# Routed experts: the weight splits of a block in three coarse steps, in another order

## What was changed

The high halves are written in two pieces of 1408 columns (gate/up) and one of 1536 (down) instead of four and three. VectorE subtracts gate/up pieces 0 and 1 in one operation, piece 2 in another, and the whole down half in a third; GpSimd keeps piece 3 alone. On VectorE the low half of the transposed hidden tile now comes ahead of the weights, and the product comes between the two gate/up operations; on ScalarE the silu comes between the two gate/up copies. `ahead` and `behind` read the block's expert number from SBUF for use in two steps.

```diff
--- before.py
+++ after.py
@@ -1270,11 +1270,28 @@
                     return 0
                 return self.eng.value_load(block_expert[0:1, bass.ds(m, 1)], min_val=self.least, max_val=E - 1)
 
-        def gu_raw(e, c):
-            return raw[0][:, bass.ds(e, 1), c].rearrange("p e n -> p (e n)")
-
-        def d_raw(e, j):
-            return raw[1][:, bass.ds(e, 1), j].rearrange("p e n -> p (e n)")
+            def ahead(self, m, u):
+
+                value = self(m)
+                if u == 0:
+                    self.odd = value
+                return value
+
+            def behind(self, m, u):
+
+                return self(m) if u == 0 else self.odd
+
+        def gu_raw(e, c0, c1):
+            return raw[0][:, bass.ds(e, 1), c0:c1].rearrange("p e c n -> p (e c n)")
+
+        def d_raw(e):
+            return raw[1][:, bass.ds(e, 1)].rearrange("p e j n -> p (e j n)")
+
+        def gu_part(w, c0, c1):
+            return w[:, c0:c1].rearrange("p c n -> p (c n)")
+
+        def d_all(w):
+            return w[:].rearrange("p j n -> p (j n)")
 
         @block.sync
         def _(sp):
@@ -1343,8 +1360,12 @@
                     pe.wait_ge(s_gate, n + 1)
                     pe.wait_ge(s_h, n + 1)
                 for c in pieces:
-                    if streamed:
-                        pe.wait_ge(s_gulo[c % 2], 2 * n + c // 2 + 1)
+                    if streamed and c == 0:
+                        pe.wait_ge(s_gulo[0], 2 * n + 1)
+                    if streamed and c == 2:
+                        pe.wait_ge(s_gulo[0], 2 * n + 2)
+                    if streamed and c == 3:
+                        pe.wait_ge(s_gulo[1], n + 1)
                     for k in range(2):
                         f = slice(k * F, (k + 1) * F)
                         mm = matmul3(pe, gu_ps[:, u, k, 0:F], xT[:, u, c, :], xT_lo[:, u, c, :], gu_hi[:, c, f],
@@ -1367,8 +1388,8 @@
                 pe.wait_ge(s_hTl, n + 2)
                 pe.wait_ge(s_y, n + 1)
                 for j in range(FC):
-                    if streamed:
-                        pe.wait_ge(s_dlo, FC * n + j + 1)
+                    if streamed and j == 0:
+                        pe.wait_ge(s_dlo, n + 1)
                     mm = matmul3(pe, y_ps[:, u, :], hT[:, j, :], hT_lo[:, j, :], d_hi[:, j, :], d_lo[:, j, :],
                                  j == 0, j == FC - 1)
                     if streamed:
@@ -1423,18 +1444,18 @@
                 act.wait_ge(s_h, n + 1)
                 act.activation(act_gate[:, u], gu_ps[:, u, 0, 0:F], ACT.Silu).then_inc(s_gate, 1)
 
-            def gu_high(m, c, e):
+            def gu_high(m, half, e):
 
                 if not isinstance(m, int) or m >= 1:
-                    act.wait_ge(s_gu_used, KC * (m - 1) + c + 1)
-                act.activation(gu_hi[:, c], gu_raw(e, c), ACT.Copy).then_inc(s_guhi, 1)
+                    act.wait_ge(s_gu_used, KC * (m - 1) + 2 * half + 2)
+                act.activation(gu_part(gu_hi, 2 * half, 2 * half + 2), gu_raw(e, 2 * half, 2 * half + 2),
+                               ACT.Copy).then_inc(s_guhi, 1)
 
             def d_high(m, e):
 
-                for j in range(FC):
-                    if not isinstance(m, int) or m >= 1:
-                        act.wait_ge(s_d_used, FC * (m - 1) + j + 1)
-                    act.activation(d_hi[:, j], d_raw(e, j), ACT.Copy).then_inc(s_dhi, 1)
+                if not isinstance(m, int) or m >= 1:
+                    act.wait_ge(s_d_used, FC * m)
+                act.activation(d_all(d_hi), d_raw(e), ACT.Copy).then_inc(s_dhi, 1)
 
             def hidden_copy(n):
                 act.wait_ge(s_ht, n + 3)
@@ -1448,17 +1469,15 @@
                     if left >= 2:
                         if left == 2:
                             act.wait_ge(next_loaded, 64)
-                        e = expert(n + 2)
-                        gu_high(n + 2, 0, e)
-                        gu_high(n + 2, 1, e)
+                        e_gu = expert.ahead(n + 2, u)
+                        gu_high(n + 2, 0, e_gu)
                     hidden_copy(n)
                     if left >= 3:
                         rows_copy(n + 2, u)
                     if left >= 2:
-                        gu_high(n + 2, 2, e)
-                        gu_high(n + 2, 3, e)
                         silu(n + 1, 1 - u)
-                    d_high(n + 1, expert(n + 1))
+                        gu_high(n + 2, 1, e_gu)
+                    d_high(n + 1, expert.behind(n + 1, u))
                 else:
                     hidden_copy(n)
                     if left >= 3:
@@ -1472,11 +1491,11 @@
             if streamed:
                 act.wait_ge(loaded, 48 * E)
                 e0, e1 = expert(0), expert(1)
-                for c in range(KC):
-                    gu_high(0, c, e0)
+                for half in range(2):
+                    gu_high(0, half, e0)
                 rows_copy(1, 1)
-                for c in range(KC):
-                    gu_high(1, c, e1)
+                for half in range(2):
+                    gu_high(1, half, e1)
                 silu(0, 0)
                 d_high(0, e0)
             else:
@@ -1497,18 +1516,17 @@
                 dve.wait_ge(s_ht, n + 1)
                 dve.tensor_tensor(hidden[:, u], act_gate[:, u], gu_ps[:, u, 1, 0:F], ALU.mult).then_inc(s_h, 1)
 
-            def gu_low(m, c, e):
-
-                dve.wait_ge(s_guhi, KC * m + c + 1)
-                dve.tensor_tensor(gu_lo[:, c], gu_raw(e, c), gu_hi[:, c].bitcast(F32), ALU.subtract).then_inc(
-                    s_gulo[0], 1)
+            def gu_low(m, half, e):
+
+                c0, c1 = (0, 2) if half == 0 else (2, 3)
+                dve.wait_ge(s_guhi, 2 * m + half + 1)
+                dve.tensor_tensor(gu_part(gu_lo, c0, c1), gu_raw(e, c0, c1), gu_part(gu_hi, c0, c1).bitcast(F32),
+                                  ALU.subtract).then_inc(s_gulo[0], 1)
 
             def d_low(m, e):
 
-                for j in range(FC):
-                    dve.wait_ge(s_dhi, FC * m + j + 1)
-                    dve.tensor_tensor(d_lo[:, j], d_raw(e, j), d_hi[:, j].bitcast(F32), ALU.subtract).then_inc(
-                        s_dlo, 1)
+                dve.wait_ge(s_dhi, m + 1)
+                dve.tensor_tensor(d_all(d_lo), d_raw(e), d_all(d_hi).bitcast(F32), ALU.subtract).then_inc(s_dlo, 1)
 
             def gathered(m, par, i):
 
@@ -1535,19 +1553,19 @@
                     dve.tensor_tensor(y[:, u], res[:, u], y_ps[:, u], ALU.add).then_inc(s_y, 1)
 
             def step(n, u, i, left):
-                if streamed and left >= 2:
-                    e = expert(n + 2)
-                    gu_low(n + 2, 0, e)
                 dve.wait_ge(s_hT, n + 2)
                 dve.tensor_tensor(hT_lo[:], ht_ps[:], hT[:].bitcast(F32), ALU.subtract).then_inc(s_hTl, 1)
+                if streamed and left >= 2:
+                    e_gu = expert.ahead(n + 2, u)
+                    gu_low(n + 2, 0, e_gu)
                 if left >= 3:
                     rows_low(n + 2, u)
-                if streamed and left >= 2:
-                    gu_low(n + 2, 2, e)
                 if left >= 2:
                     product(n + 1, 1 - u)
+                if streamed and left >= 2:
+                    gu_low(n + 2, 1, e_gu)
                 if streamed:
-                    d_low(n + 1, expert(n + 1))
+                    d_low(n + 1, expert.behind(n + 1, u))
                 result(n, u, i)
             dve.sem_inc(s_xTl, 1)
             dve.sem_inc(s_hTl, 1)
@@ -1560,10 +1578,10 @@
             if streamed:
                 e0, e1 = expert(0), expert(1)
                 gu_low(0, 0, e0)
-                gu_low(0, 2, e0)
+                gu_low(0, 1, e0)
                 rows_low(1, 1)
                 gu_low(1, 0, e1)
-                gu_low(1, 2, e1)
+                gu_low(1, 1, e1)
                 product(0, 0)
                 d_low(0, e0)
             else:
@@ -1596,10 +1614,9 @@
             def gu_low(m):
 
                 e = expert(m)
-                for c in range(1, KC, 2):
-                    pool.wait_ge(s_guhi, KC * m + c + 1)
-                    pool.tensor_tensor(gu_lo[:, c], gu_raw(e, c), gu_hi[:, c].bitcast(F32), ALU.subtract).then_inc(
-                        s_gulo[1], 1)
+                pool.wait_ge(s_guhi, 2 * m + 2)
+                pool.tensor_tensor(gu_part(gu_lo, 3, 4), gu_raw(e, 3, 4), gu_part(gu_hi, 3, 4).bitcast(F32),
+                                   ALU.subtract).then_inc(s_gulo[1], 1)
 
             def step(n, u, i, left):
                 if left >= 2:
```

## The program it belongs to

```python
h1 = jnp.einsum('nc,eic->eni', xf, w1)
h2 = jnp.einsum('nc,eic->eni', xf, w2)
h = jax.nn.silu(h1) * h2
eo = jnp.einsum('eni,eci->enc', h, w3)
y = jnp.einsum('enc,ne->nc', eo, comb)
```

## Baseline

| what | value |
|---|---|
| time before, median of 3 runs | 2093.07 us (2088.61 to 2094.67) |
| span of the profiled execution | 2093.3 us |
| busy over the span | TensorE 88%, VectorE 62%, ScalarE 41%, GpSimd 35% |
| expert stream of layer 0, 640 to 680 us: busy of 40 us | TensorE 37.05, VectorE 37.86, ScalarE 33.27, GpSimd 21.30 |
| expert stream of layer 1, 1750 to 1800 us: busy of 50 us | TensorE 47.05, VectorE 47.73, ScalarE 42.01, GpSimd 27.20 |
| granted TensorE clock in both stretches | 1.00 |

### Profiler output for the unedited kernel

How to read it: one execution, slowest core, us unless ns; L and a number is a source line. 1 busy time by engine, 2 the same in 40 slices (tenths; PEclk the granted TensorE clock), 3 DMA queues, 4 the chain that set the end, 5 groups by cost and what they waited for, 6 DMA issues and landing times. The chain is left out here.

```text
span 2093.3 us, 32467 instructions
## 1 busy us (share of the span) xinstructions
PE 1836.7 (88%) x9426; PEld 1567.4 (75%) x9426; DVE 1294.0 (62%) x1896; ACT 848.8 (41%) x1304; POOL 730.3 (35%) x488
## 2 busy tenths in 40 slices
PE   7679999499799998895968999999959889999798
PEld 5457777388688887894646888888748788888798
DVE  2267676533699999453646554555343389999755
ACT  1133322122588887221224232323112178888521
POOL 0033332322355554220006353434242145555322
PEclk9989999699899999997999999999969999999999
DMA  8843451289322321467772313130049812232255
GB/s 287 261 154 144 175 182 64 87 296 321 130 71 70 132 70 65 144 198 277 209 226 81 111 36 111 36 114 25 21 160 315 316 54 70 89 119 74 71 178 174
DMA packets 175678, 299.22 MB, mean 143 GB/s; under 512 B 15234, under 2 KB 67074, under 8 KB 173314
## 3 DMA queue, kind: packets, MB, share of 16 engines
q1 hardware_dynamic: 131458, 248.13, 35.1%
q0 software_dynamic: 10368, 33.56, 5.0%
q10 hardware_dynamic: 33792, 16.78, 2.8%
HBM read 183.86 MB, written 114.56 MB: 143 GB/s over the span
## 5 line engine op out<-in xcount | busy, mean ns | idle before, releaser
L1601 POOL TENSOR_TENSOR m_gu_lo<-m0w_gu,m_gu_hi 128x704 fp32r<-128x704 f32 x80 | 155.1, 1939 | 156.0 <-ACT m_gu_hi L1430 155.9
L1601 POOL TENSOR_TENSOR m_gu_lo<-m1w_gu,m_gu_hi 128x704 fp32r<-128x704 f32 x80 | 154.0, 1925 | 157.5 <-ACT m_gu_hi L1430 157.5
L1430 ACT ACTIVATE m_gu_hi<-m1w_gu 128x704 fp32r (+1 forms) x160 | 126.3, 793 | 31.4 <-PE m1e_gu_ps L99 27.3
L1430 ACT ACTIVATE m_gu_hi<-m0w_gu 128x704 fp32r (+1 forms) x160 | 126.2, 793 | 30.6 <-PE m0e_gu_ps L99 26.1
L1583 POOL DMA_INDIRECT sorted_rows<-m_src,m_slot x64 | 61.9, 968 | 156.6 <-DMA m_src<-xn 133.3
L97 PE MATMUL t_s_ps<-t_a_hi,t_x_hi 128*128 128x512 f32 x256 | 107.5, 420 | 7.5 <-DVE t_z L846 5.4
L1503 DVE TENSOR_TENSOR m_gu_lo<-m0w_gu,m_gu_hi 128x704 fp32r<-128x704 f32 x80 | 106.8, 1335 | 6.9 <-ACT m_gu_hi L1430 6.8
L1503 DVE TENSOR_TENSOR m_gu_lo<-m1w_gu,m_gu_hi 128x704 fp32r<-128x704 f32 x80 | 106.0, 1326 | 7.9 <-ACT m_gu_hi L1430 7.9
L97 PE MATMUL t_q_ps<-t_wq_hi,t_x_hi 128*128 128x512 f32 x256 | 102.7, 401 | 5.8 <-ACT t_qsq L713 4.1
L97 PE MATMUL t_o_ps<-t_v_hi,t_p_hi 128*128 128x512 f32 x256 | 105.3, 411 | 2.3 <-DVE logits L877 1.9
L97 PE MATMUL m1e_gu_ps<-m_gu_hi,m1e_xT 128*128 128x352 f32 x312 | 105.1, 337 | 0.6 <-DVE m_gu_lo L1503 0.6
(11 more groups left out here) (350 smaller groups left out, 5325.0 us busy)
## 6 DMA issues: line engine op xcount, KB each, us to landing
expert_rows<-m_y SPq DMA_DIRECT2D x78, 256.0 KB, 2.0
v<-p_v_st SPq DMA_DIRECT2D x64, 256.0 KB, 4.1
a<-p_a_st ACTq DMA_DIRECT2D x64, 256.0 KB, 5.6
a_raw<-a SPq DMA_DIRECT2D x32, 512.0 KB, 6.4
v_raw<-v SPq DMA_DIRECT2D x32, 512.0 KB, 8.9
m_src<-xn SPq DMA_DIRECT2D x64, 256.0 KB, 4.6
m_res<-x SPq DMA_DIRECT2D x64, 256.0 KB, 6.2
m0w_gu<-in_gu SPq DMA_DIRECT2D x9, 1408.0 KB, 7.9
```

The lines of the kernel that those rows point to most:

```text
L1430: act.activation(gu_hi[:, c], gu_raw(e, c), ACT.Copy).then_inc(s_guhi, 1)
L1601: pool.tensor_tensor(gu_lo[:, c], gu_raw(e, c), gu_hi[:, c].bitcast(F32), ALU.subtract).then_inc(s_gulo[1], 1)
```

## On the chip

The kernel now needs 1.1% more time.

| | median us | range | runs |
|---|---|---|---|
| before | 2092.68 | 2088.61 to 2094.67 | 4 |
| changed | 2117.78 | 2108.04 to 2119.92 | 4 |

The ratio is 1.0108, 95% interval 1.0083 to 1.0132: 25 us slower by the medians, where 16 us faster was forecast.

The account below looks back on a forecast made before the run. VectorE was taken to set the pace in the expert streams at about 7.1 us a block; 14 us gained there plus perhaps 2 us from fewer instructions and register reads gave 2077 us, range 2060 to 2095 us.

Parts of the forecast that it names:

- a VectorE that is full: Expert streams, rival theory in the experiments: VectorE's operations, with 0.8 us of its last gate/up piece waiting for GpSimd, set the pace.
- the wait aimed at: Expert streams: TensorE's down product waits for the hidden tile's low half, 45.8 us in all; the change removes most.
- VectorE then sets the pace, about 7.1 us a block: Expert streams: VectorE's third piece and GpSimd wait give about 7.1 us a block; 78 x 0.18 = 14 us gained.
- fewer register reads add perhaps 2 us: Expert streams: fewer instructions and register reads gain perhaps 2 us beyond the 14 us.
- GpSimd's hold on VectorE: Expert streams: GpSimd's remaining piece mostly starts first, so 0.9 to 1.3 us of VectorE's wait stays in each block.
- The forecast's own way to a slower time: Expert streams: GpSimd's full 1.7 us precedes VectorE's last piece; 7.4 us or more a block, about 2102 us; slower: 0.14.
- TensorE's bound of 6.7 us: Expert streams: without the down product's wait for the hidden tile's low half, a block would take about 6.7 us.

## Looking back

### Why the prediction was wrong

**The main cause.** The change made each block of the expert streams a closed ring through TensorE, ScalarE and VectorE, 7.4 to 7.6 us long where a block took 7.3 before, and one link of the ring is VectorE's read of the expert number from SBUF, which the change put behind the wait for the hidden tile. With that read alone moved ahead of the wait, the kernel took 2098.7 us instead of 2117.8: 19 of the 25 us by the medians, and a block fell from 7.5 to 7.3 us. With the read done twice at the same place it took 2182.2 us, and the block grew by 0.83 us, nearly what the gap at the read grew by (0.87 to 1.01). So the cost of the read's place is shown in both directions. That it acts through the ring, and not through a VectorE that is full, is shown by a third run: with GpSimd's subtraction left out VectorE's last piece took 0.89 us instead of 1.68, VectorE stood idle in every block, and a block still took 7.55 us.

**Right: the wait aimed at goes away.** The prediction took TensorE's 23.0 us of waiting for the hidden tile's low half in layer 0 as the loss to be removed. It fell to 5.6 us. But the time didn't come back: TensorE waits instead, in nearly every block, at the next block's first gate/up product, for the low half of its rows. Where 0.23 us lay between the starts of the last down matmul and the first gate/up matmul in an undisturbed block, 0.7 to 1.0 us do now in most blocks. The old wait came about every third block and was long; the new one is short and comes in nearly every block. The rows' low half stands behind the weight subtraction, and that now has to follow the low half that was moved forward.

**Wrong: "VectorE then sets the pace, about 7.1 us a block".** This is the step that failed. It added up VectorE's operations and GpSimd's hold on them, but followed no chain from engine to engine; the ring set the pace, at 7.5 us. The sum itself was low as well: with the read moved VectorE is full, busy for 237.95 of 240 us, and a block takes 7.3 us. The chain, in start-to-start times of one block: 2.30 us for TensorE's half of gate/up until ScalarE may overwrite the weights, 1.28 for ScalarE's one copy of 1408 columns, 0.51 for the hidden copy, 0.93 for the low half of the hidden tile with the register read behind it, 1.54 for the 1408-column subtraction, 0.82 for the rows' low half; 7.38 us, the whole period. Merging two pieces lowers the operations' sum (on ScalarE 1.38 us for 1408 columns against 2 x 0.79) and still lengthens the chain, since in each engine's program nothing behind the first piece may start before the second is done.

**Wrong in sign: "fewer register reads add perhaps 2 us".** VectorE does make fewer of them (116 instead of 154). But in the block looked at before the change the read was over when its value was needed: the load began 0.95 us ahead of the subtraction, while VectorE was still at an earlier operation. Behind a wait that ends late it shows as 0.38 us of idle time in each block. From the start of the hidden tile's low half to that of the subtraction 0.93 us pass with the read between them, and 0.47 with the read moved ahead, so it costs 0.46 us at this place. The count of reads was no measure of their cost; their place was.

**Right in kind: GpSimd's hold on VectorE.** The prediction kept 0.9 to 1.3 us of it in each block. VectorE's last gate/up piece took 1.68 us on average in the changed kernel against 0.88 undisturbed, 0.8 us; with the register read moved it took 1.91, which makes 1.03. The Trainium skill, page "SBUF — State Buffer", section "Who interferes with whom", states that a VectorE instruction with two SBUF inputs contends with a GpSimd instruction that reads SBUF, and that the order of issue decides which of the two is blocked. This case's traces agree in both directions (0.88 us with GpSimd stretched from 1.72 to 2.44 us where VectorE started first, 2.25 us with GpSimd at 1.72 where GpSimd did). But as a price it was hidden behind the ring: with GpSimd's subtraction left out altogether the kernel still took 2112.8 us, where a VectorE that sets the pace would have given about 2055. The forecast's own way to a slower time, GpSimd's full 1.7 us in front of VectorE's piece, is therefore not what happened, though its 2102 us lay on the right side.

**Why there was no gain even without the read.** Moving the read gave 2098.7 us, not the 2077 that was forecast. VectorE is then busy for 237.95 of 240 us: the piece taken over from GpSimd and the remaining wait for GpSimd fill what the shorter ring frees. With both the read moved and GpSimd's subtraction left out the kernel took 2089.1 us, which is the kernel before within the interval (0.9958 to 1.0006). TensorE's bound of 6.7 us was no wrong figure: in the kernel before, TensorE did two blocks of three in 6.7 and 6.8 us, and the third in 8.4 with its wait (from one first gate/up matmul to the next). It is not reached in that last run, where a steady block takes 6.92 and 7.22 us in turn. There TensorE still stands behind VectorE in each block, by waits too short for the list: the first gate/up matmul starts 0.13 or 0.35 us behind the end of the rows' low half. The first matmul behind such a stop also takes longer (0.42 us against 0.32 in gate/up, 0.50 against 0.39 in the down product). What would take this last 0.3 us a block out was not tested.

**The two halves of the change need each other.** The old order with coarse steps took 2194.5 us, the new order with fine pieces 2171.9 us. With coarse steps in the old order the hidden tile's low half stands behind a 1408-column copy and a 1408-column subtraction, and the down product waits 1.56 us a block. With the new order and fine pieces the down pieces meet GpSimd's two subtractions and take 1.14 us each on average, against 0.82 before.

### What to carry to other kernels

When work is merged or reordered in a loop that several engines share, add up the ring from an engine's first use of a buffer back to its next one, start to start, and not only each engine's busy time: here every engine had idle time in each block (VectorE was busy 224.59 of 240 us) and still the period rose. Look for register reads behind a semaphore wait that ends late, and put them ahead of it: behind it the read stood as 0.38 us of idle time in every block, ahead of it as none. When two limits lie within some per cent of each other, removing the one that comes second shows nothing as long as the first stands: leaving out GpSimd's subtraction gave 5 us, which the noise covers, and about 10 us once the read was moved. So an edit that yields nothing doesn't prove that its target costs nothing. And a list of waits is no full account: TensorE's listed waits in layer 0 came to less than before here (20.2 us against 23.0) while the time grew.

### What the runs showed that was not expected

- In these traces VectorE's register load does not run ahead of an operation that waits for a semaphore in the same queue: without GpSimd's subtraction VectorE stood idle for 0.58 us until the hidden copy came, its waiting operation started at 648.03 us, and the load began at 648.1; in the changed kernel it was 649.24 and 649.3, and so in nearly every block of both. Where the operations ahead only stood in line (the kernel before), it ran 0.95 us ahead of its use. The Trainium skill, page "Perfetto Trace Analysis", section "Sequencer Loop", lists engine instructions as pushed into a queue, where they wait for their semaphores, and control instructions as executed in microcode. The section doesn't say to which of the two a register load belongs; if it is a control instruction, it could have started during the wait, and these traces don't show it doing so.
- One read's load lasts 0.30 us in the rows, but the whole of it was dearer: it put 0.46 us between the starts of the operations on either side of it (0.93 us against 0.47), though it ran beside the first of them, and a second read right behind it put 0.87 to 1.01 us more.
- Two GpSimd subtractions close behind each other held up a row of three VectorE subtractions from 1.88 to 4.92 us, in the run with the new order and fine pieces.
